# Mixtures begun on unscaled tiles, the mean of x2 from its parts, a transposed x5 from centred weights, and a new plan of PSUM banks

**Profile.** How to read it: one execution, slowest core, us unless ns; L and a number is a source line. 1 busy time by engine, 2 the same in 40 slices (tenths; PEclk the granted TensorE clock), 3 DMA queues, 4 the chain that set the end, 5 groups by cost and what they waited for, 6 DMA issues and landing times.

```text
span 109.9 us, 2603 instructions
## 1 busy us (share of the span) xinstructions
PE 100.7 (92%) x981; PEld 84.7 (77%) x981; DVE 67.1 (61%) x213; ACT 50.1 (46%) x133; POOL 11.3 (10%) x37
## 2 busy tenths in 40 slices
PE   6999899999899999999999768989969979999991
PEld 6795688777699999999976425648846958899990
DVE  0314646785654966655566867789865594494462
ACT  5121533678365444444841969587800450363320
POOL 2401006102210100000014011000001000100000
PEclk9999999999999999999999999999999999999999
DMA  2899999999999800000000000000000000000000
GB/s 44 286 360 400 361 341 413 425 419 419 431 429 402 355 23 3 0 0 6 0 0 3 0 0 0 6 0 0 6 0 0 0 0 6 0 0 0 6 0 24
DMA packets 3339, 14.20 MB, mean 129 GB/s; under 512 B 504, under 2 KB 1152, under 8 KB 2432
## 3 DMA queue, kind: packets, MB, share of 16 engines
q1 hardware_dynamic: 3328, 14.04, 32.4%
HBM read 13.98 MB, written 0.07 MB: 128 GB/s over the span
## 4 chain that ended last, share of the span: by engine, by line
PE 78%; DVE 12%; DMA 3%; ACT 2%; issue 2%; SPq 0%; DVEq 0%
PE PS L910 70%; PE PS L1215 5%; DVE nmx L645 5%; DMA head<-in_early 3%; PE PS L915 1%; PE PS L1094 1%; DVE ex L486 1%; DVE um L505 1%; ACT xe L862 1%; DVE mx L484 1%; DVE m L422 1%; DVE ctxN L655 1%; DVE ctxT L655 1%; ACT vb L780 1%; DVE yT L408 1%
## 5 line engine op out<-in xcount | busy, mean ns | idle before, releaser
L910 PE MATMUL PS<-yT,wab 128*128 128x128 f32 x124 | 15.2, 276 | 0.0
L910 PEld LDWEIGHTS PS<-yT,wab 128*128 128x128 f32 x124 | 14.5, 192 | 0.0
L855 ACT ACTIVATE sa<-PS,head 128x128 f32<-128x128 f32 x32 | 9.3, 367 | 11.1 <-PE PS L910 11.1
L862 ACT ACTIVATE xe<-PS,nmx 128x512 f32<-128x512 f32 x16 | 10.8, 686 | 5.8 <-DVE nmx L645 5.8
L1215 PE MATMUL PS<-head,xe 128*128 128x128 f32 x64 | 10.0, 284 | 2.2 <-ACT xe L862 1.4
L645 DVE TENSOR_REDUCE nmx<-PS 128x1 f32<-128x512 f32 x16 | 9.9, 683 | 3.4 <-PE PS L910 3.4
L1215 PEld LDWEIGHTS PS<-head,xe 128*128 128x128 f32 x64 | 6.8, 140 | 6.7 <-ACT xe L862 4.4
L585 DVE SCALAR_TENSOR_TENSOR hT<-PS,head,sa 128x128 f32<-128x128 f32 x30 | 8.6, 343 | 4.1 <-PE PS L910 2.6
L910 PE MATMUL PS<-blank 128*128 128x128 f32 (+1 forms) x51 | 9.5, 327 | 1.0 <-POOL blank L321 1.0
L910 PEld LDWEIGHTS PS<-blank 128*128 128x128 f32 (+1 forms) x51 | 7.5, 215 | 2.0 <-POOL blank L321 1.0
L334 POOL TENSOR_TENSOR rs<-mv,half 128x1 f32<-128x1 f32 x7 | 3.9, 554 | 48.0 <-DVE mv L388 45.7
(11 more groups left out here) (220 smaller groups left out, 180.6 us busy)
## 6 DMA issues: line engine op xcount, KB each, us to landing
wab<-in_wab SPq DMA_DIRECT2D x4, 1024.0 KB, 15.7
wgu<-in_wgu SPq DMA_DIRECT2D x1, 2304.0 KB, 25.3
wdn<-in_wdn SPq DMA_DIRECT2D x4, 512.0 KB, 16.5
wdo<-in_wdo SPq DMA_DIRECT2D x1, 1152.0 KB, 27.3
ctxT<-in_early SPq DMA_DIRECT2D x2, 512.0 KB, 5.3
ctxN<-in_ctxN SPq DMA_DIRECT2D x1, 1024.0 KB, 8.5
w<-in_w SPq DMA_DIRECT2D x1, 512.0 KB, 9.0
w<-in_w SPq DMA_DIRECT2D x1, 384.0 KB, 6.5
```

What stands on the lines that cost most here:

```text
L855: a.activation(sa[:, n % 4], PS[:, ab_banks(e, f)[0], f * P:(f + 1) * P], ACT.Silu, bias=cv(C_B1A + n)).then_inc(s["sa"], 1)
L862: a.activation(xe[:, n % 3], PS[:, n % NJ, :], ACT.Exp, bias=nmx[:, n:n + 1], accum_out=smx[:, n:n + 1]).then_inc(s["xe"], 1)
L910: return t.matmul(o, lhsT, rhs, start=start, stop=stop, skip_group_check=True)
```

**Timings so far.**

| | us |
|---|---|
| median of 3 executions | 112.35 (111.77 to 112.51) |
| profiled execution, its own time | 112.0 |
| its span in the trace | 109.9 |
| busy: PE, PEld, DVE, ACT, POOL | 100.7, 84.7, 67.1, 50.1, 11.3 |

**Computes.**

```python
x = x + attn(layernorm(x))                      # -> x2
xn = layernorm(x) * rsqrt(mean(layernorm(x)**2) + eps) * ln_w
logits = xn @ Wg + bg                           # 8 experts, top 2, softmax over them
x = x + sum_e w_e * ((silu(xn @ W1a_e + b1a_e) * (xn @ W1b_e + b1b_e)) @ W2_e + b2_e)    # -> x3, F = 512
x = x + cross_attention(layernorm(x), ctx)      # -> x4, 16 heads of 8, 512 keys a batch
x = x + causal_attention(layernorm(x)) @ W_proj + b_proj                                 # -> x5
xn = layernorm(x)
idx = argmax(xn @ router.T)
x = x + shared_mlp(xn) + silu(xn @ gate_e.T) * (xn @ up_e.T) @ down_e.T  (e = idx, all 8 computed, F = 256)
```

**Change tried.**

1. Before the first mixture: the transpose of x2 less its mean is made in bank 7 by two products, one that spreads the mean (times -1/128 by `neg_id`) and one of x2 with the identity. The sum of a row of x2 comes from the sums of its two parts (`sums`), so that it doesn't wait for x2. All four `b` products of expert 0, instead of two, run on zT. Four background products move from here to the time after the mixture.
2. The late cross attention: scores from the second batch on go to banks 0, 1, 6, 7, the transposes to other banks, and the order of turns, scores, copies and values is another; VectorE makes eight whole copies and a half one instead of seven and a half one. The spread of the softmax sums is one set of four products for all batches (`by_token`, `of_head`), behind the last values, and so are the two products that begin x4.
3. Before the second mixture: x5 less its mean is made transposed, from a centred W_proj and bias (`w_out`, `b_out`) and x4 less its mean (`tzc`), by products beside those that make x5. The router's product and all four products of expert 0, and the two `up` products of expert 1, run on zT and are scaled behind. The table of Silu is asked for before the scale is kept.

```diff
-FILL = dict(start=6, s0=1, qx=2, x=4, y5=1, v3=1, s3=3, o3=5)
+FILL = dict(start=6, s0=1, x=4, y5=1, v3=1, s3=3, o3=2)
...
-        U_X, O_X = (7, 7, 3, 4), 2
+        U_X, O_X, RX_BANK = (3, 3, 6, 7), 2, 4
+        def s_bank(n):
+            return n if n < NJ else (0, 1, 6, 7)[n % NJ]
         def x_bank(n):
-            return 4 + n % 3
+            return n + 4 if n < 2 else (4, 5, 2)[(n - 1) % 3] if n > 3 else n
+        COPIES_V, COPIES_A = (0, 2, 3, 4, 7, 10, 11, 12), (1, 5, 6, 8, 9, 13, 14)
...
-            return (3, 2, 2, 6, 0, 1, 2, 3)[u]
+            return (3, 2, 2, 6, 5, 0, 2, 4)[u]
...
+        def by_token(engine, b, inv):
+            return engine.tensor_tensor(rxt[:, :, b], inv.unsqueeze(2).broadcast_to([P, NJ, L]),
+                                        sel.unsqueeze(1).broadcast_to([P, NJ, L]), ALU.mult)
...
# GpSimd
+            g.wait_ge(s["tz_sum"], 1)
+            g.tensor_scalar(sums[:, 2:3], sums[:, 1:2], rs[:, 2:3], sums[:, 0:1], ALU.mult, ALU.add).then_inc(s["x2_sum"], 1)
...
+            g.tensor_scalar(w_out[:], w2[:, 7], cen[:, 2:3], None, ALU.subtract).then_inc(s["w_out"], 1)
+            g.tensor_scalar(b_out[:], row[:, R_BPROJ:R_BPROJ + D], cen[:, 3:4], None, ALU.subtract).then_inc(s["b_out"], 1)
...
+            g.tensor_tensor(tzc[:], yN[:], b_out[:], ALU.add).then_inc(s["tzc"], 1)
...
# VectorE
+            v.tensor_reduce(sums[:, 0:1], xb[:], AX, ALU.add).then_inc(s["xb_sum"], 1)
...
+            v.tensor_reduce(sums[:, 1:2], tz[:], AX, ALU.add).then_inc(s["tz_sum"], 1)
             v.scalar_tensor_tensor(xs[2][:], tz[:], rs[:, 2:3], xb[:], ALU.mult, ALU.add).then_inc(s["x"], 1)
-            layernorm(3, 2, xs[2][:])
-            scaled(2, cv(C_LNW))
+            statistics(2, xs[2][:])
+            copied(2, cv(C_LNW))
+            scaled(2)
...
-            for b in range(B):
-                for j in range(NJ):
-                    peak(b * NJ + j)
-                if b:
-                    turned(b * NJ - 1)
-                turned(b * NJ)
-                if b == 2:
-                    own(0)
-                norm(b)
+            peaks(0)
+            turned(0)
+            norm(0)
+            peaks(1)
+            turned(2)
+            turned(3)
+            turned(4)
+            norm(1)
+            peaks(2)
+            turned(7)
+            own(0)
+            turned(10)
+            norm(2)
+            peaks(3)
+            turned(11)
+            turned(12)
+            norm(3)
...
+            by_token(v, B - 1, rx[:, B - 1]).then_inc(s["rmx_last"], 1)
+            turned(15)
+            own(1)
+            done = own(2)
+            finish(slice(0, B - 1), done)
+            done = own(3)
+            finish(slice(B - 1, B), done)
...
-            layernorm(6, 5, x5, keep)
+            statistics(5, x5)
+            keep()
...
+            def rescaled(dst, bank, k):
+                v.tensor_tensor(dst, PS[:, bank, k * 256:(k + 1) * 256].rearrange("p (f t) -> p f t", f=FC1),
+                                rw[:, 1].unsqueeze(1).broadcast_to([P, FC1, P]), ALU.mult).then_inc(s["early1"], 1)
...
# ScalarE
+            a.activation(zT[:], PS[:, 7, 0:P], ACT.Copy).then_inc(s["yT"], 1)
+            a.activation(warm[:], half[:], ACT.Silu)
             keep_rstd(5)
...
# TensorE
-            bg(11)
-            turn_y(3)
-            bg(1)
+            bg(7)
+            mm(PS[:, 7, 0:P], sums[:, 2:3].broadcast_to([P, P]), neg_id[:], stop=False)
+            t.wait_ge(s["x"], 2)
+            mm(PS[:, 7, 0:P], xs[2][:], ident, start=False).then_inc(s["yN_turned"], 1)
+            bg(3)
+            early_b0((0,))
             spread_rstd(2)
-            bg(2)
+            early_b0((1, 2, 3)).then_inc(s["early_mm"], 1)
...
             bg(7)
-            turn_y(4)
+            turn_y(3)
             spread_rstd(3)
-            bg(1)
+            bg(2)
             mm(PS[:, 7, 0:P], w2[:, 0], yT[:]).then_inc(s["qx_mm"], 1)
-            fill(6, FILL["qx"])
+            bg(3)
...
-                    t.wait_ge(s["xe"], NJ * b)
+                    t.wait_ge(s["xe"], NJ * b if b > 1 else 2)
...
+            scores(0)
+            fill(6, FILL["x"])
+            turn(0)
+            turn(1)
+            scores(1)
+            for n in range(2, 7):
+                turn(n)
+            scores(2)
+            turn(7)
+            values(0)
+            for n in range(8, 11):
+                turn(n)
+            scores(3)
+            turn(11)
+            values(1)
+            for n in range(12, 16):
+                turn(n)
+            values(2)
+            values(3)
+            for j in range(NJ):
+                last = mm(PS[j * QW:(j + 1) * QW, RX_BANK, 0:P], of_head, rxt[:, j].rearrange("p b t -> p (b t)"))
+            last.then_inc(s["rmx_turned"], 1)
+            mm(PS[:, O_X, 0:P], cv(C_BV1).broadcast_to([P, P]), w2[:, 3])
+            mm(PS[:, O_X, 0:P], ident, tz[:], start=False)
...
+            mm(PS[:, 7, 0:P], tzc[:], ident, stop=False)
...
             mm(PS[:, 6, 0:P], aT3[:], w2[:, 7], start=False).then_inc(s["o3_mm"], 1)
+            mm(PS[:, 7, 0:P], w_out[:], aT3[:], start=False).then_inc(s["yN_turned"], 1)
             fill(3, FILL["o3"])
-            turn_y(6)
-            spread_rstd(5)
...
-            up1(0)
-            mm(PS[:, 6, 0:E0N], yT[:], wr[:, 1]).then_inc(s["lg_mm"], 1)
-            up1(1)
+            half1(0, 1, zT[:])
+            t.wait_ge(s["x5"], 1)
+            mm(PS[:, 6, 0:E0N], zT[:], wr[:, 1]).then_inc(s["lg_mm"], 1)
+            half1(0, 0, zT[:]).then_inc(s["gu_mm"], 1)
+            spread_rstd(5)
+            half1(1, 1, zT[:], 7)
+            t.wait_ge(s["yT"], 11)
+            half1(1, 0, yT[:]).then_inc(s["gu_mm"], 1)
             up1(2)
```

More of the change, by code:

```diff
@@ L58 @@
 K_MH = K_ALIBI + NJ * L
-N_CONST = K_MH + HL
+K_RT = K_MH + HL
+N_CONST = K_RT + QW
 MASKED = -1e30
@@ L155, in build @@
         rw = sb("rw", [P, 2, D])
-        early_b = sb("early_b", [P, 2, D])
-        early_u = sb("early_u", [P, FC1, D])
+        early_b = sb("early_b", [P, FC0, D])
+        early_g = sb("early_g", [P, FC1, D])
+        early_u = sb("early_u", [P, 2, FC1, D])
+        neg_id = sb("neg_id", [P, P])
+        sums = sb("sums", [P, 3])
+        cen = sb("cen", [P, 4])
+        w_out = sb("w_out", [P, D])
+        b_out = sb("b_out", [P, D])
+        tzc = sb("tzc", [P, D])
         xs = [x0] + [sb(f"x{i}", [P, D]) for i in range(1, 7)]
@@ L397, in layernorm, with copied @@
                     meanwhile()
-            def scaled(n, gain=None):
+            def copied(n, gain=None):
                 v.wait_ge(s["yN_turned"], 2 * n)
@@ L593, in add0 @@
                                        ALU.mult, ALU.add).then_inc(s["acc"], 1)
-            v.wait_ge(s["ab_mm"], 1)
+            v.wait_ge(s["early_mm"], 1)
             v.wait_ge(s["rw"], 1)
-            v.tensor_tensor(early_b[:], PS[:, ab_banks(0, 0)[1], 0:2 * P].rearrange("p (f t) -> p f t", f=2),
-                            rw[:, 0].unsqueeze(1).broadcast_to([P, 2, P]), ALU.mult).then_inc(s["v_step"], 1)
-            v.wait_ge(s["v_step"], step())
+            for h in range(2):
+                v.tensor_tensor(early_b[:, 2 * h:2 * h + 2], PS[:, ab_banks(0, 0)[1], h * 2 * P:(h + 1) * 2 * P].rearrange("p (f t) -> p f t", f=2),
+                                rw[:, 0].unsqueeze(1).broadcast_to([P, 2, P]), ALU.mult).then_inc(s["v_step"], 1)
+                v.wait_ge(s["v_step"], step())
             for f in range(FC0):
@@ L631, in _ @@
                     add0(e - 1)
+                if e == 5:
+                    v.tensor_reduce(cen[:, 0:1], w2[:, 7], AX, ALU.add).then_inc(s["v_step"], 1)
+                    v.tensor_reduce(cen[:, 1:2], row[:, R_BPROJ:R_BPROJ + D], AX, ALU.add).then_inc(s["v_step"], 1)
+                    step()
+                    v.wait_ge(s["v_step"], step())
+                    v.tensor_scalar(cen[:, 2:4], cen[:, 0:2], 1.0 / D, None, ALU.mult).then_inc(s["cen"], 1)
             add0(E0N - 1)
@@ L665, in own @@
                 v.tensor_tensor(umx[:, b], PS[:, U_X[b], 0:P].rearrange("p (h t) -> p h t", h=HL),
[L666 to L667 removed]
+                                mask_f.unsqueeze(2).broadcast_to([P, HL, L]), ALU.mult).then_inc(s["umx"], 1)
+                v.wait_ge(s["umx"], b + 1)
                 v.tensor_reduce(sux[:, b], umx[:, b].rearrange("p h t -> p t h"), AX, ALU.add).then_inc(s["v_step"], 1)
[L669 removed]
@@ L670, in own, with finish @@
-                v.wait_ge(s["rmx_turned"], b + 1)
-                v.tensor_tensor(oTx[:, b * L:(b + 1) * L], sux[:, b], rx_turned(b), ALU.mult).then_inc(s["oTx"], 1)
+                return step()
+            def finish(batches, ready):
+                v.wait_ge(s["v_step"], ready)
+                v.wait_ge(s["rmx_turned"], 1)
+                v.tensor_tensor(oTx[:].rearrange("p (b t) -> p b t", b=B)[:, batches], sux[:, batches],
```

(141 more changed lines are left out.)

126 lines of the change are left out of this document (73 added, 53 removed).

**Estimate beforehand.** TensorE was taken to set the end of both mixtures, with VectorE and the scores taking turns in the late cross attention. 0.7 - 0.1 + 0.9 + 1.0 = 2.5 us off 112.35 gave 109.85, say 109.8; range 108.2 to 111.5.

**Outcome.** Run time went down by 1.5%.

| | before | after |
|---|---|---|
| median, us | 112.34 (4 runs) | 110.58 (110.17 to 111.15, 4 runs) |
| ratio, 95% interval | | 0.985 (0.981 to 0.990) |
| profiled execution, its own time and span | 112.0, 109.9 | 111.15, 109.4 |
| busy: PE, PEld, DVE, ACT, POOL | 100.7, 84.7, 67.1, 50.1, 11.3 | 99.8, 83.2, 68.2, 50.0, 13.8 |

The kernel is 1.5% faster, 1.76 us. Some executions of a kernel fall into a slower state; the medians, here and in the experiments, are of all of them, and the ratios leave the slow ones out. The two profiled executions differ by less, 0.5 us of span, because the one after lost time in its head.

What follows compares the result with a forecast made beforehand.

Steps and rivals of the forecast that it cites:

- The term for x2: Before the first mixture: four background products (1.1 us) leave, one for the mean (0.27) is added; 0.7 us gained.
- The bill behind the first mixture: After the first mixture: four background products reappear, two replacing fillers, the rest mostly fitting under VectorE; 0.1 us back.
- its term of 0.9 us: Late cross attention: shorter VectorE waits for scores, less an extra copy and a longer tail; net gain 0.9 us.
- a third of its wait: Cross attention, third batch: still waits for four exponentials, but regains about a third of VectorE's 1.18 us through the new order.
- The additional copy on VectorE: Late cross attention: an extra copy on VectorE costs up to 0.6 us.
- The loss that I feared in it: Cross attention tail: `finish` for three batches waits for queued products and delays VectorE's last batch; some 0.6 us added.
- The term for x5: Before the second mixture: first zT product 1.1 us sooner, less 0.1 for the x5 wait and rescaling; 1.0 us gained.
- VectorE's rescaling: Second mixture: rescaling and the router's wait for x5 may take 0.1 us; in the slower case added rescaling stalls TensorE.
- The way in which it might have ended slower: Cross attention queues block each other (0.6 us more per batch), `finish` adds 1 us, rescaling stalls TensorE: 113.4 us; slower 0.04.

**Why the prediction was right in its range and wrong in its terms.**

The forecast was 2.5 us faster, from 112.35 to 109.8 us, with a range of 108.2 to 111.5. The kernel took 110.58 us, 1.76 less; between fixed points of the two traces the gain is 1.43 us. The main cause is the late cross attention, 1.16 us, of which 0.8 come from one step: the scores of its second batch go to banks that are free after two exponentials in place of four. With only that condition put back, the stretch from the first scores to the output product took 23.49 us in place of 22.69. The normalisation of x5 gives 0.64 us in the stretch behind that product, and the stretch ahead of the first scores, around x2 and x3, takes 0.37 back. The terms together came out 1.07 us too high; the range, 3.3 us wide, had room for that. Without a gain of 0.35 us in the tail of the cross attention, which I had not counted, the sum would have been further off: that part is luck.

- **The term for x2 failed, and its sign with it.** I took TensorE for the bound there and counted every product taken away as time: 0.7 us gained. (At 0.27 us a product, too: six of them took 1.44 us to the start of the next, 0.24 each.) I saw the early products start at about 31.4 us instead of 32.40; they began at 32.98, which is 32.10 without the shift of 0.88 us that the head brought. The four background products that moved away only uncovered a wait. The sum of x2's second part was written on VectorE at 31.10 us, GpSimd had added the parts at 31.61, and the product of the mean began at 31.76; the copy zT was written 1.48 us behind x2, before the change 1.67 (30.39 to 32.06). Those 0.2 us were eaten by the products behind zT, now four early ones, the spread and four more, nine in place of eight, and x2's own delay of 0.08 us came on top. I had put most of the mean's product before x2; it began 0.41 us after x2. With x2 put back as before, the stretch from the first background product to the first scores was 0.25 us shorter, not longer. With three background products set into TensorE's idle time of 0.61 us, nothing changed: from the first background product to the router's passed 5.69 us both times, which shows that a chain over three engines and not TensorE's work bounds the place.
- **The bill behind the first mixture was mis-sized.** I allowed 0.1 us for the background products that reappear there; 0.27 us were lost. Three products in place of two fillers ahead of the first scores cost 0.14. The other 0.12 I had not seen: the power on GpSimd for x3's deviation took 0.66 us in place of 0.55 in every kernel with the centred weights made on GpSimd, and 0.55 without them.
- **The cross attention came out above its term of 0.9 us, by other parts than counted.** The second batch won 0.82 us, where its wait had been 1.06. The third batch, for which I had hoped for a third of its wait, won nothing: 4.95 us between batches, before 4.94. Its scores still wait for all four exponentials. The additional copy on VectorE, priced at up to 0.6 us, cost nothing either: it lies in the wait for the third batch, which fell from 1.18 to 0.58 us. The tail, from the last batch's peaks to the output product, gave 0.35 (7.67 us in place of 8.02) where I had counted nothing. The loss that I feared in it is there: 1.49 us from the end of the last values to the output product, before 1.04. The values themselves ended 0.80 us nearer to the peaks, with the products of x4's bias and residual no longer ahead of them; that these are the reason was not tried apart. With the early multiplication of three batches taken out of VectorE's queue, 0.35 us of the loss came back.
- **The term for x5 was too high: 1.0 us counted, 0.64 measured,** and 0.53 with the 0.11 that its centred weights cost on GpSimd. The first product began 1.13 us nearer to the product on aT, as I had said. But the product that spreads the deviation, which had filled a wait ahead of the mixture, now stands inside it and costs 0.22 us, and TensorE waited 0.27 us in short gaps, since that spread stood behind two others and yT came late. With the spread moved ahead of those two, 0.27 us came back (one execution). VectorE's rescaling, which I had named as the loss, cost nothing: from the weight load of the first down product on, the two kernels keep the same pace, 9.01 us to the last addition before and 9.00 after, and the weight loads between yT and there have no gap.
- **The way in which it might have ended slower**, orders that block each other at 113.4 us, did not come about: the later batches kept their 4.95 us.

The Trainium skill says in "TensorE: Matmul & The Clock Gate", section "The mechanism", that matmuls start and end strictly in the order of the program, while weight loads can be pulled ahead of them. The traces agree: the spread of x5's deviation was ready at 94.32 us and ran at 94.99, behind the two gate products, its weight load began at 94.88, and moving it in the program moved yT. The same section says that each 32x32 tile of the array can hold weights of its own and compute another slice of the output, so that tiles overlap. The traces fit that: the eight instructions with 32 columns of weights that spread the softmax sums took 0.40 us together, where eight of full width took 1.06. Their weight loads are shorter too, 0.24 against 0.97 us, and no run tells the two reasons apart.

**What to carry to other kernels.**

Before work is counted as gained because it leaves the busiest engine, look at the chain that the next step waits for: filler work hides a wait, and taking it away shortens nothing until the chain over the other engines is shorter. A product that is moved from a wait into a dense stretch costs its full time, and in a queue that runs in order it belongs where its operand comes, not where its result is first read. Compare stages between fixed points of the traces: here they repeat within 0.02 us, while the whole times of one kernel scatter by half a per cent or more. The comparison says nothing of what lies outside the fixed points, so the head and the store of the output are looked at apart.

**What the runs showed of the hardware.**

- The same power of a 128x1 column on GpSimd took 0.66 us when the two instructions ahead of it on that engine had been subtractions on 128x128 tiles (0.60 to 0.62 us each), and 0.55 us when the one ahead had been another power: 0.66 in all six traces with those subtractions, 0.55 in the two without. Behind a multiply-add of a 128x1 column it took 0.55 us too (at 32.00 us in the kernel after), so it is not every instruction of another kind that does it. Why was not tried.
- The head of the program varies in two ways. One is the landing of the context: in the seven traces with the same loads, where the second four products on it waited, they went on between 8.59 and 9.47 us. The other is TensorE's pace: in the execution with the earlier spread, products of 128x128 by 128x128 followed each other every 0.43 us from 5.46 us on, in place of 0.22 in the kernel after, though the granted clock in its trace stands at its full level (1.00) throughout; the products on the context began at 10.36 us there, between 7.80 and 8.78 in the other seven traces. In the run in which the scores of the second batch wait again, the slow pace lasted to 6.8 us. Over all eight traces the first background product behind the self attention began between 28.60 and 30.40 us. What sets either stays open.
- The wait for the store of the output (64 KB) was 1.2 us in seven traces and 2.5 us in the eighth, with the same store.
